# Attention on one core: the collected value products leave PSUM through VectorE in place of ScalarE

## The chip, the cores and the metric

One core of a Trainium2 chip runs the whole kernel. The metric is the device time of that core in microseconds, the median of the runs; lower is better.

## What is computed

The input is 16 images of 1024 tokens with 64 channels. A token-mixing layer comes first, then attention with a distance effect, then a routed feed-forward layer, with a layer norm behind the last two. The part that this document is about is the attention, with 8 heads of 8 channels; cut to what matters:

```python
scores = einsum('bhqd,bhkd->bhqk', q, k) / sqrt(dk)
p_ = softmax(where(mask, scores, -1e32)) * mask            # causal
distcum, disttotal = cumsum(p_, -1), p_.sum(-1, keepdims=True)
dist = sqrt(clip((disttotal - distcum) * pos, 0))          # pos = |i - j|
effect = clip(exp(dist * -softplus(gammas)), 1e-5, 1e5)
p = softmax(where(mask, scores * effect, -1e32)); p[:, :, 0, :] = 0
out = einsum('bhqk,bhkd->bhqd', p, v)
```

So each row of scores goes through two softmaxes, with a running sum between them.

## The kernel before

Three phases follow one another: a token phase, the attention phase (`attention_phase`, from L514), and a channel phase. The change touches the attention phase alone.

*Tiling.* A **group** is one image and two heads; there are 64 (`NSTEP`). A group has 16 **units** (`UNITS`), 8 query blocks of 128 rows for each of its two heads, in the order 7, 0, 6, 1, 5, 2, 4, 3. Because of the causal mask a unit's width runs from 128 to 1024 keys: 1024, 128, 896, 256, 768, 384, 640, 512, twice per group. Eight units are called a half-group here; their widths are the same in each, so the trace repeats after a half-group.

*Staging.* The work is a hand-written software pipeline. Time goes in **slots**, 16 per group, and each stage handles the unit that entered so many slots before (constants at L42 to L46). `at(i, c, s, delay)` gives the group and unit of a stage in slot s. Within a slot each engine runs its own stages in the order in which its step function writes them, and semaphores connect the engines:

- TensorE (`pe_step`, L653): second scores of the unit 10 slots back (`pe_back`, which waits for VectorE's weigh of the unit before, as `s2` is single), transposes of the unit 12 back (`pe_transposes`, into `tp`), each followed by the value products of the tile two before (`pe_values`, into `op`), then for every fourth unit `pe_rows` (L624), and at last the first scores of the unit that enters (`pe_front`, into one of two `s1`).
- ScalarE (`act_step`, L674): exponentials of the transposed tiles (L684, `pt`), **the copy of `op` into `ot` (L689)**, a square root by exponential (L694), the effect (L698), two logarithms (L703), and the first exponential (L708, in `s1`).
- VectorE (`dve_step`, L712): the weigh (L720: effect times second scores, with the row maximum), the copy of the finished rows into `o` (L730), the row maximum of the first scores (L735), the running sum (L744, the scan) and two small operations on the totals (L748, L749, `most`).
- GpSimd (`pool_step`, L752): shift (L759), clip (L765) and the product with the distance (L770).
- SyncE loads the next group's `qs`, `ks` and `vals` and stores `o` (`sp_step`, L784).

*The value products.* `op` is one PSUM bank of 128x512 f32. The value products of four units lie side by side in it, each spread over up to four row strips. When the fourth unit is done (u % 4 == 3), the bank is copied to one of two `ot` in SBUF; TensorE then adds the strips up with four matmuls against `fold` (`pe_rows`, L632, into a free corner of `tp`), and VectorE copies the result to `o` one slot later (L730). The copy is issued at stage delay `OUT` = 14, so for u = 3, 7, 11, 15 it falls into slots 1, 5, 9 and 13. In slots 1 and 9 VectorE's row maximum is the 1024-wide one, in slots 5 and 13 the 768-wide one. Three waits go with it:

```python
                    act.wait_ge(sem("products"), m.n * NT + tiles_of(u)[-1] + 1)   # L688, before the copy
                pe.wait_ge(sem("ot"), m.n * NQ + u // 4)                           # L616, next four units' first products
            pe.wait_ge(sem("ot"), m.n * NQ + q + 1)                                # L626, before pe_rows
```

*Order around it.* On TensorE, the last products of the four units are issued in the slot before the copy's, ahead of that slot's `pe_front`. In the copy's own slot TensorE does second scores and the transposes of a first tile, and then waits for `ot`, in `pe_values` and in `pe_rows`. The order of stages inside each step function is written by hand; no planner sets it. The step of a group is unrolled; a hardware loop (`Fori`, L804) runs four groups per turn, 15 turns, with three steps written out before it and three behind.

Of the kernel before, what the change touches and what calls it, by code (L numbers as in the profile page):

```python
# [37 lines left out]
NT = len(TILES)  # L38
# [7 lines left out]
OUT, ROWS, KEEP = 14, 14, 15  # L46
# [18 lines left out]
def first(m):  # L65
    return isinstance(m.n, int) and m.n == 0
# [6 lines left out]
def tiles_of(u):  # L73
    return [k for k, tile in enumerate(TILES) if tile[0] == u]


def rows_bank(q):

    return (tiles_of((4 * q + 5) % NU)[-1] + 1) % 2


def alone(eng, sem):

    eng.sem_inc(sem("passed"), 1)
# [429 lines left out]
def attention_phase(nc, a, st, hold):  # L514
# [5 lines left out]
    with ExitStack() as c:  # L520
# [3 lines left out]
        def sem(n):  # L524
            if n not in names:
                names[n] = c.enter_context(nc.semaphore("b_" + n))
            return names[n]
# [9 lines left out]
        ot = [sb(f"ot{i}", [P, 512]) for i in range(2)]  # L537
# [5 lines left out]
        op = c.enter_context(nc.psum_tensor("op", [P, 512], F32))  # L543

        def group(i, c):


            if isinstance(i, int) and not 0 <= PER * i + c < NSTEP:
                return None
            return Group(i * PER + c, c % 2, i * (PER // 2) + c // 2, c % HP)  # L550

        def at(i, c, s, delay):

            d, u = divmod(s - delay, NU)
            return group(i, c + d), u

        def span(m, u, k0=0, k1=None):

            lo = START[u] + 1
            return xe[m.p][:, lo + k0:lo + (WIDTH[u] if k1 is None else k1)]  # L560

        def behind(m, u):

            return xe[m.p][:, START[u]:START[u] + WIDTH[u]]

        def limit(m, u):
            h = m.s * G + UNITS[u][0]
            return par[:, 1, h:h + 1]

        def rate(m, u):  # L570
            h = m.s * G + UNITS[u][0]
            return par[:, 0, h:h + 1]

        def whole(m, u):

            return xe[m.p][:, START[u]:START[u] + WIDTH[u] + 1]

        def totals(m, u):

            return xe[m.p][:, START[u]:START[u + 1] + 1:START[u + 1] - START[u]]  # L580

        def two(m, u):

            return xe[m.p][:, START[u]:START[u + 1] + WIDTH[u + 1] + 1]
# [89 lines left out]
        def act_step(act, i, c):  # L674
            for s in range(NU):
                m, u = at(i, c, s, EXP2)
                if m:

                    for k in tiles_of(u):
                        n = TILES[k][2]  # L680
                        act.wait_ge(sem("transposed"), m.n * NT + k + 1)
                        if not first(m) or k >= NPT:
                            act.wait_ge(sem("products"), m.n * NT + k - NPT + 1)
                        act.activation(pt[k % NPT][:, 0:n * P], tp[k % 2][:, 0:n * P], ACT.Exp, scale=-1.0).then_inc(sem("exp2"), 1)  # L684
                m, u = at(i, c, s, OUT)
                if m and u % 4 == 3:

                    act.wait_ge(sem("products"), m.n * NT + tiles_of(u)[-1] + 1)  # L688
                    act.copy(ot[u // 4 % 2][:], op[:]).then_inc(sem("ot"), 1)  # L689
                m, u = at(i, c, s, ROOT)  # L690
                if m and u % 2 == 0:

                    act.wait_ge(sem("log"), m.n * NU + u + 2)
                    act.activation(two(m, u), two(m, u), ACT.Exp, scale=0.5).then_inc(sem("root"), 1)  # L694
                m, u = at(i, c, s, EFFECT)
                if m and u % 2 == 0:
                    act.wait_ge(sem("root"), m.n * (NU // 2) + u // 2 + 1)
                    act.activation(two(m, u), two(m, u), ACT.Exp, scale=rate(m, u)).then_inc(sem("effect"), 1)  # L698
                m, u = at(i, c, s, LOG)
                if m and u % 2 == 0:  # L700
                    for v in (u, u + 1):
                        act.wait_ge(sem("clipped"), m.n * NU + v + 1)
                        act.activation(whole(m, v), whole(m, v), ACT.Ln, scale=rtot[:, m.p, v:v + 1], bias=tiny[:, 0:1]).then_inc(sem("log"), 1)  # L703
                m, u = at(i, c, s, EXP)
                if m:

                    act.wait_ge(sem("negmax"), m.n * NU + u + 1)
                    act.activation(s1[u % 2][:, 0:WIDTH[u]], s1[u % 2][:, 0:WIDTH[u]], ACT.Exp,  # L708
                                   bias=negmax[:, m.p, u:u + 1]).then_inc(sem("exp1"), 1)


        def dve_step(dve, i, c):  # L712
            for s in range(NU):
                m, u = at(i, c, s, WEIGH)
                if m:

                    dve.wait_ge(sem("effect"), m.n * (NU // 2) + u // 2 + 1)
                    dve.wait_ge(sem("scores2"), m.n * NU + u + 1)
                    alone(dve, sem)
                    dve.tensor_tensor_reduce(out=span(m, u), in0=span(m, u), in1=s2[:, 0:WIDTH[u]], scale=1.0, scalar=-3.4e38,  # L720
                                             op0=ALU.mult, op1=ALU.max, accum_out=max2[:, m.p, u:u + 1]).then_inc(sem("weighted"), 1)
                m, u = at(i, c, s, KEEP)
                if m and u % 4 == 3:

                    q = u // 4
                    dve.wait_ge(sem("rows"), m.n * NQ + q + 1)
                    if q == 0:
                        dve.wait_ge(sem("o_stored"), m.n * 16 + 1)
                    pairs = o[:, UNITS[u][0], :].rearrange("p (a w) -> p a w", a=4)
                    dve.tensor_copy(pairs[:, 0:4:3, :] if q % 2 == 0 else pairs[:, 1:3, :],  # L730
                                    tp[rows_bank(q)][:, 0:4 * VW].rearrange("p (a w) -> p a w", a=2)).then_inc(sem("o"), 1)
                m, u = at(i, c, s, MAX)
                if m:
                    dve.wait_ge(sem("scores1"), m.n * NU + u + 1)
                    dve.tensor_reduce(negmax[:, m.p, u:u + 1], s1[u % 2][:, 0:WIDTH[u]], AX.X, ALU.max,  # L735
                                      negate=True).then_inc(sem("negmax"), 1)
                m, u = at(i, c, s, SCAN)
                if m:

                    old, _ = at(i, c, s, SCAN + 2 * NU)  # L740
                    if old:
                        dve.wait_ge(sem("transposed"), old.n * NT + tiles_of(u)[-1] + 1)
                    dve.wait_ge(sem("exp1"), m.n * NU + u + 1)
                    dve.tensor_tensor_scan(behind(m, u)[:, ::-1], s1[u % 2][:, 0:WIDTH[u]][:, ::-1],  # L744
                                           zero[:, 0:1].to_broadcast([P, WIDTH[u]]), 0.0, ALU.add, ALU.add).then_inc(sem("scan"), 1)
                    if u % 2 == 1:
                        dve.wait_ge(sem("scan"), m.n * NU + u + 1)
                        dve.reciprocal(rtot[:, m.p, u - 1:u + 1], totals(m, u - 1))  # L748
                        dve.tensor_scalar(most[:, m.p, u - 1:u + 1], totals(m, u - 1), limit(m, u), None, ALU.mult).then_inc(sem("rtot"), 1)  # L749
# [60 lines left out]
        with nc.Block() as block:  # L810
# [17 lines left out]
            @block.vector  # L828
            def _(dve):

                for p in range(2):
                    for g in range(G):
                        dve.memset(qs[p][g][D:KP, :], 0.0).then_inc(sem("pads"), 1)
                        dve.memset(ks[p][g][D:KP, :], 0.0).then_inc(sem("pads"), 1)
                    for u in range(NU):
                        dve.memset(xe[p][:, START[u] + WIDTH[u]:START[u] + WIDTH[u] + 1], 0.0).then_inc(sem("cleared"), 1)
                dve.memset(zero[:], 0.0).then_inc(sem("cleared"), 1)
                dve.memset(tiny[:], TINY).then_inc(sem("cleared"), 1)
                dve.memset(op[:], 0.0).then_inc(sem("cleared"), 1)

                dve.sem_inc(sem("weighted"), 1)
                dve.wait_ge(sem("cleared"), 2 * NU + 3)
                steps(dve, dve_step)

            @block.scalar
            def _(act):

                act.preload_act_table_set("natural_log_exp_and_others")
                act.wait_ge(sem("cleared"), 2 * NU + 3)
                steps(act, act_step)  # L850
# [455 lines left out]
```

## Time and profile before

| what | us |
|---|---|
| median of 3 runs (lowest, highest) | 4298.01 (4287.84, 4309.74) |
| the profiled execution's own time | 4301.38 |
| its span in the profile | 4299.3 |
| busy over the span: TensorE, VectorE, ScalarE, GpSimd | 3461.0, 3515.4, 3530.6, 2894.8 |
| mean granted TensorE clock (1 is full) | 0.845 |

Busy time counts each engine's own instructions. An average over the span mixes three phases; the attention phase takes the stretch from about 560 to 4000 us. In a timeline line the first number is the start, the second the time recorded for the instruction; the next instruction of the same engine often starts before that time is over. Brackets give the idle time before an instruction and the instruction that ended it.

### The profile page before, as it was taken

What the parts mean: (1) busy time and instruction counts of PE and PEld (TensorE: products, weight loads), DVE (VectorE), ACT (ScalarE), POOL (GpSimd) and SP (SyncE); (2) the same over time, 40 slices, a digit from 0 to 9 for tenths busy, and PEclk for the clock granted to TensorE, in tenths of its full rate; (3) what the DMA queues carried; (4) which work ended last, traced back from release to release, by engine and by line L of the source; (5) the groups of instructions that cost most, each with busy time, mean ns of one, the idle gap of its engine ahead of it and who ended that gap; (6) DMA issues with size and microseconds to landing.
All of it is one profiled execution on the core that took longest, in us unless ns stands there. A gap on an engine that the chain in (4) does not pass through costs nothing. (4 is left out here: it accounts for less than half of the span.)

```text
span 4299.3 us, 85756 instructions
## 1 busy us (share of the span) xinstructions
PE 3461.0 (81%) x24768; PEld 1715.5 (40%) x24768; DVE 3515.4 (82%) x6167; ACT 3530.6 (82%) x5175; POOL 2894.8 (67%) x3124
## 2 busy tenths in 40 slices
PE   6888758878787878888878787878787878888798
PEld 2333224444444434444444443444444444444443
DVE  5676678888888988888888888888898888888476
ACT  1222269999999999999999999999999999999444
POOL 0101168888787888887878788878787878888100
PEclk9999968888888888887778888887788878888899
DMA  2222200000000000000000000000000000000121
GB/s 95 62 59 62 52 27 16 15 16 15 16 15 16 15 16 15 16 15 16 15 16 15 16 15 16 15 16 15 16 15 16 15 16 15 16 15 9 35 53 35
DMA packets 90057, 102.65 MB, mean 24 GB/s; under 512 B 25792, under 2 KB 58944, under 8 KB 89024
## 3 DMA queue, kind: packets, MB, share of 16 engines
q1 hardware_dynamic: 89536, 96.64, 8.1%
q8 instruction: 212, 3.47, 0.3%
q14 instruction: 309, 2.53, 0.2%
HBM read 66.20 MB, written 30.41 MB: 22 GB/s over the span
## 5 line engine op out<-in xcount | busy, mean ns | idle before, releaser
L770 POOL TENSOR_TENSOR xe<-xe,pos 128x1024 f32<-128x1024 f32 (+7 forms) x1024 | 1348.7, 1317 | 167.4 <-DVE xe L744 156.5
L744 DVE TENSOR_TENSOR_SCAN xe<-s,zero 128x1024 f32<-128x1024 f32 (+7 forms) x1024 | 1378.5, 1346 | 12.4 <-ACT s L708 10.8
L594 PE MATMUL s<-ks,qs 96*128 96x512 bf16 (+3 forms) x3072 | 965.1, 385 | 505.9 <-DVE max L720 301.0
L646 PE MATMUL tp<-ident,xe 128*128 128x128 f32 x4608 | 996.9, 336 | 112.2 <-ACT pt L684 103.0
L765 POOL TENSOR_SCALAR xe<-xe,most 128x1024 f32<-128x1024 f32 (+7 forms) x1024 | 759.7, 742 | 398.4 <-DVE most L749 397.5
L735 DVE TENSOR_REDUCE negmax<-s 128x1 f32<-128x1024 f32 (+7 forms) x1024 | 771.4, 753 | 245.4 <-PE s L595 236.7
L708 ACT ACTIVATE s<-s,negmax 128x1024 f32<-128x1024 f32 (+7 forms) x1024 | 787.8, 769 | 127.3 <-DVE negmax L735 126.8
L703 ACT ACTIVATE xe<-xe,tiny,rtot 128x1025 f32<-128x1025 f32 (+7 forms) x1024 | 862.2, 927 | 0.0
L720 DVE CUSTOM_DVE_ANT_0 xe<-xe,s 128x1024 f32<-128x1024 f32 (+7 forms) x1024 | 754.7, 737 | 88.6 <-issue 82.2
L759 POOL TENSOR_SCALAR xe<-xe,max 128x1024 f32<-128x1024 f32 (+7 forms) x1024 | 764.6, 747 | 72.5 <-DVE max L720 72.4
L684 ACT ACTIVATE pt<-tp 128x512 f32<-128x512 f32 (+3 forms) x1536 | 763.6, 552 | 46.2 <-PE tp L646 25.2
L619 PE MATMUL op<-pt,vals 128*9 128x128 f32 x9216 | 719.8, 314 | 75.1 <-ACT ot L689 74.1
L646 PEld LDWEIGHTS tp<-ident,xe 128*128 128x128 f32 x4608 | 615.4, 169 | 412.1 <-issue 195.7
L698 ACT ACTIVATE xe<-xe,par 128x1154 f32<-128x1154 f32 x512 | 677.6, 1323 | 0.0
L594 PEld LDWEIGHTS s<-ks,qs 96*128 96x128 bf16 x3072 | 259.8, 111 | 974.9 <-DVE max L720 500.2
L694 ACT ACTIVATE xe<-xe 128x1154 f32<-128x1154 f32 x512 | 635.7, 1242 | 0.0
L595 PE MATMUL s<-maskb,identb 128*128 128x128 bf16 x2048 | 498.7, 247 | 0.0
L619 PEld LDWEIGHTS op<-pt,vals 128*9 128x9 f32 x9216 | 177.0, 90 | 413.5 <-issue 254.8
L632 PEld LDWEIGHTS tp<-fold,ot 128*128 128x128 f32 x2048 | 277.3, 210 | 61.2 <-issue 60.3
L632 PE MATMUL tp<-fold,ot 128*128 128x9 f32 x2048 | 301.0, 275 | 0.7 <-ACT ot L689 0.7
L595 PEld LDWEIGHTS s<-maskb,identb 128*128 128x128 bf16 x2048 | 225.3, 110 | 173.6 <-issue 92.7
L223 POOL TENSOR_TENSOR rest<-qk,part 128x1024 f32<-128x1024 f32 x16 | 34.1, 2129 | 326.4 <-DVE part L271 326.4
(140 smaller groups left out, 2456.5 us busy)
## 6 DMA issues: line engine op xcount, KB each, us to landing
qs<-qk_parts SPq DMA_DIRECT2D x384, 48.0 KB
ks<-qk_parts SPq DMA_DIRECT2D x384, 48.0 KB
qk_parts<-part SPq DMA_DIRECT2D x96, 128.0 KB, 2.2
xT<-in_xT SPq DMA_DIRECT2D x32, 256.0 KB, 3.7
value_rows<-va SPq DMA_DIRECT2D x64, 72.0 KB, 1.6
vals<-value_rows SPq DMA_DIRECT2D x64, 72.0 KB, 1.8
attended_rows<-o SPq DMA_DIRECT2D x64, 72.0 KB, 1.6
os<-attended_rows SPq DMA_DIRECT2D x16, 288.0 KB, 2.9
```

The lines of the kernel that those rows point to most:

```text
L594: pe.matmul(dst[:, lo:hi], q, ks[m.p][g][:, lo:hi], start=True, stop=hi < w)
L619: last = pe.matmul(op[32 * i:32 * i + VW, (u % 4) * P:(u % 4 + 1) * P], vals[m.p][:, j, g * VW:(g + 1) * VW], pt[k % NPT][:, i * P:(i + 1) ...
L646: last = pe.transpose(tp[k % 2][:, i * P:(i + 1) * P], span(m, u, (j0 + i) * P, (j0 + i + 1) * P), ident[:])
L684: act.activation(pt[k % NPT][:, 0:n * P], tp[k % 2][:, 0:n * P], ACT.Exp, scale=-1.0).then_inc(sem("exp2"), 1)
L703: act.activation(whole(m, v), whole(m, v), ACT.Ln, scale=rtot[:, m.p, v:v + 1], bias=tiny[:, 0:1]).then_inc(sem("log"), 1)
L708: act.activation(s1[u % 2][:, 0:WIDTH[u]], s1[u % 2][:, 0:WIDTH[u]], ACT.Exp, bias=negmax[:, m.p, u:u + 1]).then_inc(sem("exp1"), 1)
L720: dve.tensor_tensor_reduce(out=span(m, u), in0=span(m, u), in1=s2[:, 0:WIDTH[u]], scale=1.0, scalar=-3.4e38, op0=ALU.mult, op1=ALU.max, ac ...
L735: dve.tensor_reduce(negmax[:, m.p, u:u + 1], s1[u % 2][:, 0:WIDTH[u]], AX.X, ALU.max, negate=True).then_inc(sem("negmax"), 1)
L744: dve.tensor_tensor_scan(behind(m, u)[:, ::-1], s1[u % 2][:, 0:WIDTH[u]][:, ::-1], zero[:, 0:1].to_broadcast([P, WIDTH[u]]), 0.0, ALU.add, ...
L759: pool.tensor_scalar(span(m, u), span(m, u), -1.0, max2[:, m.p, u:u + 1], ALU.mult, ALU.add).then_inc(sem("shifted"), 1)
L765: pool.tensor_scalar(span(m, u), span(m, u), most[:, m.p, u:u + 1], 0.0, ALU.min, ALU.max).then_inc(sem("clipped"), 1)
L770: pool.tensor_tensor(span(m, u), span(m, u), pos[:, T - WIDTH[u]:T], ALU.mult).then_inc(sem("far"), 1)
```

## The change

The copy of `op` into `ot`, with its wait for the products, is taken out of ScalarE's step, where it stood between the exponentials of the transposed tiles and the square root. It is put into VectorE's step, behind the weigh (L720) and ahead of the row copy (L730), the row maximum (L735) and the scan. It is in the same slots, with the same wait; the semaphore `ot` is now raised by VectorE.

```diff
@@ act_step
                         act.activation(pt[k % NPT][:, 0:n * P], tp[k % 2][:, 0:n * P], ACT.Exp, scale=-1.0).then_inc(sem("exp2"), 1)
-                m, u = at(i, c, s, OUT)
-                if m and u % 4 == 3:
-
-                    act.wait_ge(sem("products"), m.n * NT + tiles_of(u)[-1] + 1)
-                    act.copy(ot[u // 4 % 2][:], op[:]).then_inc(sem("ot"), 1)
                 m, u = at(i, c, s, ROOT)
@@ dve_step
                     dve.tensor_tensor_reduce(out=span(m, u), in0=span(m, u), in1=s2[:, 0:WIDTH[u]], scale=1.0, scalar=-3.4e38,
                                              op0=ALU.mult, op1=ALU.max, accum_out=max2[:, m.p, u:u + 1]).then_inc(sem("weighted"), 1)
+                m, u = at(i, c, s, OUT)
+                if m and u % 4 == 3:
+
+                    dve.wait_ge(sem("products"), m.n * NT + tiles_of(u)[-1] + 1)
+                    dve.tensor_copy(ot[u // 4 % 2][:], op[:]).then_inc(sem("ot"), 1)
                 m, u = at(i, c, s, KEEP)
```

## Rows read from the trace of the kernel before

**Rows 1.** A stretch: length, busy PE, PEld, DVE, ACT, POOL; clock, DMA share, GB/s.

```profile
2000.00:3000.00 1000.00, 813.71 (x6127) 418.42 (x6126) 863.53 (x1571) 955.73 (x1417) 823.82 (x898) 0.81 0.05 15
```

**Rows 2.** Waits, 1000 to 3800 us: total us, times, longest us.

```profile
PE s L594 <- DVE max L720: 256.7, 416, 6.7
DVE negmax L735 <- PE s L595: 182.8, 200, 1.8
DVE o L730 <- PE tp L632: 93.2, 97, 2.1
ACT s L708 <- DVE negmax L735: 87.9, 120, 2.8
PE tp L646 <- ACT pt L684: 82.7, 145, 1.1
DVE xe L720 <- issue: 72.2, 13, 6.2
PE op L619 <- ACT ot L689: 61.4, 155, 0.6
DVE xe L744 <- ACT s L708: 7.6, 33, 0.3
```

**Rows 3.** Line 689, the copy on ScalarE, and who waited for it, whole span.

```profile
L689 ACT COPY ot<-op x256: 585/604/820, 604.6 to 3998.9; 128x512 f32<-128x512 f32 x128
...
  PE op L619: 74.1, 187
```

**Rows 4.** VectorE's row maxima by shape, 1000 to 3800 us: busy, mean ns, idle before.

```profile
L735 DVE TENSOR_REDUCE negmax<-s 128x1 f32<-128x1024 f32 x104 | 127.3, 1224 | 44.6 <-PE s L595 42.3
...
L735 DVE TENSOR_REDUCE negmax<-s 128x1 f32<-128x768 f32 x104 | 99.1, 953 | 55.4 <-PE s L595 54.4
...
L735 DVE TENSOR_REDUCE negmax<-s 128x1 f32<-128x512 f32 x104 | 71.2, 684 | 1.2 <-PE s L595 0.9
```

**Rows 5.** Timeline of ScalarE: a copy and the instruction behind it.

```profile
2005.70 0.60 ACT L689 COPY ot<-op 128x512 f32<-128x512 f32 x1
2006.17 1.20 ACT L694 ACTIVATE xe<-xe 128x1154 f32<-128x1154 f32 x1
```

**Rows 6.** Lines 749 and 730 on VectorE, whole span: ns min/median/max.

```profile
L749 DVE TENSOR_SCALAR most<-xe,par x512: 205/234/1136, 564.6 to 3974.8; 128x2 f32<-128x2 f32 x171
...
L730 DVE COPY o<-tp x256: 188/194/199, 608.3 to 4000.7; 128x36 f32<-128x36 f32 x128
```

**Rows 7.** Timeline of three half-groups in a row, 2025 to 2105 us.

```profile
2032.63 0.41 PE L619 MATMUL op<-pt,vals 128*9 128x128 f32 x8 [0.63 <-ACT ot L689]
...
2034.06 0.20 DVE L730 COPY o<-tp 128x36 f32<-128x36 f32 x1 [0.97 <-PE tp L632]
...
2038.19 0.82 DVE L735 TENSOR_REDUCE negmax<-s 128x1 f32<-128x640 f32 x1 [0.81 <-PE s L595]
...
2040.59 0.69 DVE L735 TENSOR_REDUCE negmax<-s 128x1 f32<-128x512 f32 x1
...
2041.19 1.48 DVE L744 TENSOR_TENSOR_SCAN xe<-s,zero 128x640 f32<-128x640 f32 x1
...
2044.79 1.22 DVE L735 TENSOR_REDUCE negmax<-s 128x1 f32<-128x1024 f32 x1 [1.40 <-PE s L595]
...
2052.61 1.09 DVE L735 TENSOR_REDUCE negmax<-s 128x1 f32<-128x896 f32 x1 [0.91 <-PE s L595]
...
2061.18 0.20 DVE L730 COPY o<-tp 128x36 f32<-128x36 f32 x1 [0.96 <-PE tp L632]
...
2074.33 2.29 DVE L744 TENSOR_TENSOR_SCAN xe<-s,zero 128x1024 f32<-128x1024 f32 x1 [0.24 <-ACT s L708]
...
2085.38 0.96 DVE L735 TENSOR_REDUCE negmax<-s 128x1 f32<-128x768 f32 x1 [1.71 <-PE s L595]
...
2099.55 0.20 DVE L730 COPY o<-tp 128x36 f32<-128x36 f32 x1 [0.29 <-PE tp L632]
...
2104.04 1.09 DVE L735 TENSOR_REDUCE negmax<-s 128x1 f32<-128x896 f32 x1 [0.58 <-PE s L595]
```

## The prediction

> **What bounds the kernel now.** I read the stretches first. The attention stage runs from about 560 to 4000 us, and in a thousand microseconds of it ScalarE is busy 956, VectorE 864, TensorE 814 and GpSimd 824 [rows 1]. A reader should see that ScalarE is nearly full but not quite, and that VectorE stands 9 points behind. The stage is 64 groups, so 128 half-groups of 8 units with two copies each: 256 copies [rows 3]. Two of them in a row take 51.4 us (2052.61 to 2104.04 [rows 7]).
>
> Then the waits, which say who is late [rows 2]. ScalarE waits 88 us for VectorE's row maximum. VectorE waits 183 us for first scores, 93 us for the rows that TensorE folds out of `ot`, and hardly ever for ScalarE. TensorE waits 257 us for VectorE's weigh, 83 us for ScalarE's `pt`, and 61 us for the copy itself. So the ring that sets the pace is mostly VectorE to TensorE and back: a weigh ends, TensorE does the next slot (second scores, transposes, values, first scores), and VectorE takes the maximum of what comes out. ScalarE is the pacemaker only in some half-groups: it starts each of many half-groups late, because it waited for a maximum, and then runs full. Another 72 us of VectorE's idle time, in 13 lumps, are at the loop's turn, where the profile shows no releaser [rows 2]; 15 such turns stay as they are.
>
> **The change, part by part.** *Removed from ScalarE.* The copy lasts 604 ns in the median [rows 3], but the next instruction starts 0.47 us after it (2005.70 to 2006.17 [rows 5]). 256 x 0.47 = 120 us of ScalarE's time go. Only where ScalarE is the last to arrive is that worth anything.
>
> *Added to VectorE.* No copy of this shape from PSUM stands on VectorE. The nearest row is its own row maximum over 128x512 from PSUM: 684 ns mean [rows 4], the next instruction 0.60 us behind the start (2040.59 to 2041.19 [rows 7]). Bounds: 0.47 us (what the same copy costs ScalarE) to 0.68 us (the whole record, nothing overlapped). I take 0.60, as the engine and the source are the same: 256 x 0.60 = 154 us, between 120 and 174.
> The Trainium skill's VectorE: DVE Perf Modes (section The TRN2 errata) prices a PSUM-to-SBUF operation at 120 cycles plus one per element on VectorE and 172 plus one at ScalarE's 1.2 GHz; as an estimate that is 0.66 us against 0.57 us, so this rule speaks against the move, and by it the sum below would be some 15 us higher.
>
> *The copy's wait.* It waits for the products of unit u. TensorE issues them before the first scores of the same slot, and the maximum right behind the copy waits for those scores anyway. So the wait adds nothing, but the copy's 0.60 us is queued ahead of the row copy (`o`), the maximum and the scan, and ScalarE's first exponential and GpSimd's work wait for these. The weigh stands ahead of it, so TensorE's second scores are not held up in that slot.
>
> *First place, ahead of the 768-wide maximum.* VectorE idles there or one slot later in nearly every half-group: it waits for the 768-wide maximum (55 us in the window [rows 4]) or for the row copy (93 us, 97 times, about 0.96 each [rows 2]). In the three half-groups shown, the cover is 0.97, 0.96 and 1.71 us [rows 7]. So the copy is covered in all three. And `ot` is ready earlier: TensorE now waits 0.63 us for it at 2032.63 [rows 7], and 74 us in all [rows 3]. Where the row copy was what VectorE waited for, 0.96 of wait turns into 0.60 of work, a gain of 0.36: two in three half-groups, 0.72 per three.
>
> *Second place, ahead of the 1024-wide maximum.* Here the wait comes in lumps: 45 us in 104 half-groups [rows 4]. Of the three shown, one has 1.40 us (2044.79), which covers the copy. One has nothing there, but 0.24 us behind it, for ScalarE (2074.33), which no longer is late: exposed 0.36. One has 0.29 us at the row copy (2099.55): exposed 0.31 [rows 7]. Together 0.67 lost per three.
>
> *ScalarE's relief.* TensorE's wait of 83 us for `pt` and of 61 us for `ot` in the window [rows 2] shrinks further where ScalarE runs full, as everything behind a copy comes 0.47 us sooner. For `pt` that lies between 0 and 83 us; I take 12, because most half-groups start with ScalarE waiting for VectorE [rows 2], so it comes at the same time as before.
>
> *Sum.* 128 half-groups are 42.7 triples: 42.7 x (0.67 - 0.72) = -2 us, and -12 us: -14 us. The token and channel phases don't change. The profiled execution took 4301.4 us (span 4299.3), 3.4 above the median of 4298.0; 4301.4 - 14 = 4287, in terms of the median 4284. About 0.5% is what a measurement of this kernel can tell from no change, here 21 us, so the forecast is **no difference that can be told, with a lean to faster**.
>
> **The rivals.**
> *ScalarE is the bound.* Then the 120 us come off nearly whole: 4298 - 120 = 4178. For: 956 of 1000 busy. Against: VectorE would need 864 + 154/3.44 = 909 of the old thousand (a stage of 3.44 thousand), and ScalarE 956 - 35 = 921, in a thousand cut to 965, with all its 276 us of waits for TensorE nearly gone. Chance 0.10.
> *The fold comes earlier and the chain follows.* TensorE's 74 us behind the copy [rows 3] come off whole, since both copies are covered: 4298 - 74 = 4224; half of it, 4261, is as likely. For: TensorE is in the ring, and a wait of 0.63 us in it delays first scores by as much. Against: the second place has cover in one of three. Chance 0.24.
> *VectorE becomes the bound (the slower side).* The place is the second copy, ahead of the 1024-wide maximum, in half-groups without a lump: all of its 128 x 0.60 = 77 us is exposed, and the first place gives nothing back: 4298 + 77 = 4375. Half of it exposed gives 4336. It decides where VectorE's work (864 plus 45 of a thousand [rows 1]) plus the waits for first scores that no copy covers (0.81 us ahead of a 640-wide maximum, 0.91 and 0.58 ahead of 896-wide ones [rows 7]) passes the old length. Against: the earlier `ot`. Chance 0.22. Both copies exposed, 154 us, gives 4452: chance 0.03.
> *The copy is held up by GpSimd.* VectorE's small SBUF operation `most` lasts 205 ns at least, 234 in the median and up to 1136; the row copy from PSUM stays within 188 to 199 [rows 6]. If the new copy behaved like the first, 0.1 us more each would be 26 us (4310), and one of 0.9 us now and then puts it past 4319. The row copy, same operation and source, is nearest, so chance 0.03.
> The Trainium skill's SBUF — State Buffer (section Who interferes with whom) says that copies in a two-port mode and GpSimd lock each other out of a shared port pair, which would be this rival; it ties that to operands in SBUF, and the steady 188 to 199 ns agrees that a PSUM source stays out of it.
> *It does nothing at all*: the copy just changes engines, under the same waits. That is inside the forecast.
>
> **How the numbers follow.** Forecast 0.38 (same); faster 0.10 + 0.24 = 0.34; slower 0.22 + 0.03 + 0.03 = 0.28. The forecast's own range is 4277 to 4319. For 8 in 10, downward I take in the whole of the second rival and part of the first, 4205; upward three quarters of the exposed second copy and the dearer copy (0.68: 20 us), 4365. The clock of TensorE is uncertain for both signs: the maximum's waits for first scores differ from 0 to 1.71 us between neighbours of equal work [rows 7], and when the work moves, these lumps move.
>
> **What would show it.** In the changed profile: VectorE's copies at about 0.68 us recorded and 0.60 to the next; its wait for the rows (93 us) down to a third; TensorE's wait for `ot` under 10 us; ScalarE's wait for the maximum up from 88 to 150 us or more, with its busy share near 920; VectorE's near 910. Wrong would be: ScalarE's waits unchanged and its share still 955 (it was the bound); the waits ahead of the 1024- and 896-wide maxima as large as before with VectorE's share at 900 (nothing covers the copy); a copy's time spread far above 0.7 us (GpSimd).

## The result, and the profile after

The changed kernel takes 4193.65 us in the median (4184.14 to 4198.67, 4 runs) beside 4303.78 us for the kernel before (4 runs): ratio 0.9747, 95% interval 0.9711 to 0.9783, about 109 us faster. The forecast was 4284 us, no difference that can be told; its range, 4205 to 4365, doesn't hold the median. Below, a ratio is made into microseconds by 4304; so the change is -109.

The profiled execution took 4184.1 us (span 4181.9). First the busy line of the page and one stretch of the attention phase (columns as in [rows 1]), of the changed kernel:

```profile
PE 3430.4 (82%) x24768; PEld 1686.2 (40%) x24768; DVE 3615.8 (86%) x6423; ACT 3409.7 (82%) x4919; POOL 2895.1 (69%) x3124
```

```profile
2000.00:3000.00 1000.00, 824.94 (x6320) 422.04 (x6321) 927.63 (x1696) 952.35 (x1390) 850.49 (x925) 0.84 0.05 16
```

ScalarE lost 121 us of busy time, yet its share of the stretch went only from 956 to 952, since the stage got shorter too; VectorE went from 864 to 928 [rows 1]. The forecast had 921 and 909 of the old thousand. Counted that way, with the busy sums spread over the old 3.44 thousand, ScalarE came out at 956 - 121/3.44 = 921 and VectorE at 864 + 100/3.44 = 893: its busy time rose by 100 us (3515.4 to 3615.8), less than the 154 forecast for the copies.

The waits of the changed kernel, same window and columns as [rows 2] (lines of ScalarE and the weigh moved up by 5: L715 is the weigh, L703 the first exponential, L693 the effect; L721 is the copy, now VectorE's):

```profile
PE s L594 <- DVE max L715: 252.5, 476, 4.1
...
DVE negmax L735 <- PE s L595: 115.9, 175, 1.2
PE tp L646 <- ACT pt L684: 97.6, 180, 1.1
ACT s L703 <- DVE negmax L735: 93.6, 123, 1.4
...
DVE xe L715 <- ACT xe L693: 22.8, 7, 3.6
DVE ot L721 <- PE op L619: 21.6, 32, 1.3
...
DVE xe L715 <- issue: 17.1, 6, 3.0
...
DVE o L730 <- PE tp L632: 3.8, 9, 1.1
```

Against [rows 2]: VectorE's wait for the folded rows went from 93 to 4 us, its wait for first scores from 183 to 116, and TensorE's 61 us of waiting behind the copy are gone (no such line is left). ScalarE waits as much for the maximum as before. VectorE's own copy waits 22 us for the products, which the prediction had put at nothing. And the 72 us at the loop's turn, one lump in each of 13 turns, are 40 us in 13 (17.1 and 22.8), though the change does not touch the loop's turn.

The copy itself, by VectorE's groups in the same window (columns as in [rows 4]):

```profile
L721 DVE COPY ot<-op 128x512 f32<-128x512 f32 x217 | 148.5, 684 | 21.6 <-PE op L619 21.6
L735 DVE TENSOR_REDUCE negmax<-s 128x1 f32<-128x1024 f32 x108 | 131.1, 1214 | 5.9 <-PE s L595 5.2
...
L735 DVE TENSOR_REDUCE negmax<-s 128x1 f32<-128x896 f32 x108 | 117.8, 1091 | 49.5 <-PE s L595 48.8
...
L735 DVE TENSOR_REDUCE negmax<-s 128x1 f32<-128x768 f32 x109 | 102.8, 943 | 0.1
L735 DVE TENSOR_REDUCE negmax<-s 128x1 f32<-128x640 f32 x109 | 89.6, 822 | 53.0 <-PE s L595 53.0
```

Over the whole span, line 721 and who waited for it:

```profile
L721 DVE COPY ot<-op x256: 677/685/692, 603.8 to 3882.4; 128x512 f32<-128x512 f32 x128
...
  PEld op L619: 5.8, 21
```

It lasts 684 ns in the mean, as long as the row maximum of the same shape [rows 4]. The waits ahead of the 768- and the 1024-wide maximum, 55 and 45 us [rows 4], are 0 and 6: the two places where the copy now stands have no idle time left. Those ahead of the 896- and 640-wide ones stay, about half a microsecond each.

How the first place looks now, in the timeline of the changed kernel:

```profile
2094.73 1.08 ACT L684 ACTIVATE pt<-tp 128x512 f32<-128x512 f32 x2
2094.91 0.08 DVE L715 DVE_READ_ACCUMULATOR2_ANT max<- 128x1 f32 x1
2094.91 0.68 DVE L721 COPY ot<-op 128x512 f32<-128x512 f32 x1
...
2095.38 0.33 PE L646 MATMUL tp<-ident,xe 128*128 128x128 f32 x1
2095.51 0.94 DVE L735 TENSOR_REDUCE negmax<-s 128x1 f32<-128x768 f32 x1
2095.65 0.41 PE L619 MATMUL op<-pt,vals 128*9 128x128 f32 x8
2095.68 1.18 ACT L689 ACTIVATE xe<-xe 128x1154 f32<-128x1154 f32 x1
...
2095.98 1.06 PE L632 MATMUL tp<-fold,ot 128*128 128x9 f32 x8
```

The reader should see that the copy starts with the end of the weigh, beside ScalarE's exponentials and not behind them; TensorE finishes its transpose at 2095.7 and goes straight on with the products, where it stood still for 0.63 us before (2032.63 [rows 7]).

### The profile page after: what moved, and what is told of

It is laid out like the page before. It is cut to its first block and busy times, and to the rows that moved or that the text cites. A ratio compares the mean times of both kernels' runs of the same rounds, so it can differ in the third digit from the quotient of the medians.

```text
span 4181.9 us, 85831 instructions
## 1 busy us (share of the span) xinstructions
PE 3430.4 (82%) x24768; PEld 1686.2 (40%) x24768; DVE 3615.8 (86%) x6423; ACT 3409.7 (82%) x4919; POOL 2895.1 (69%) x3124
## 5 line engine op out<-in xcount | busy, mean ns | idle before, releaser
L646 PE MATMUL tp<-ident,xe 128*128 128x128 f32 x4608 | 985.2, 333 | 120.6 <-ACT pt L684 112.8
L735 DVE TENSOR_REDUCE negmax<-s 128x1 f32<-128x1024 f32 (+7 forms) x1024 | 768.0, 750 | 152.3 <-PE s L595 149.8
L703 ACT ACTIVATE s<-s,negmax 128x1024 f32<-128x1024 f32 (+7 forms) x1024 | 761.9, 744 | 138.8 <-DVE negmax L735 137.8
L698 ACT ACTIVATE xe<-xe,tiny,rtot 128x1025 f32<-128x1025 f32 (+7 forms) x1024 | 848.8, 901 | 0.0
L715 DVE CUSTOM_DVE_ANT_0 xe<-xe,s 128x1024 f32<-128x1024 f32 (+7 forms) x1024 | 755.2, 738 | 51.5 <-ACT xe L693 27.4
L646 PEld LDWEIGHTS tp<-ident,xe 128*128 128x128 f32 x4608 | 605.8, 167 | 416.5 <-ACT pt L684 203.8
L684 ACT ACTIVATE pt<-tp 128x512 f32<-128x512 f32 (+3 forms) x1536 | 738.1, 528 | 39.6 <-PE tp L646 25.3
L693 ACT ACTIVATE xe<-xe,par 128x1154 f32<-128x1154 f32 x512 | 663.8, 1297 | 0.0
L594 PEld LDWEIGHTS s<-ks,qs 96*128 96x128 bf16 x3072 | 243.4, 106 | 978.9 <-DVE max L715 520.0
L689 ACT ACTIVATE xe<-xe 128x1154 f32<-128x1154 f32 x512 | 622.7, 1216 | 0.0
L632 PE MATMUL tp<-fold,ot 128*128 128x9 f32 x2048 | 285.5, 267 | 0.8 <-DVE ot L721 0.8
L632 PEld LDWEIGHTS tp<-fold,ot 128*128 128x128 f32 x2048 | 261.9, 200 | 58.3 <-issue 35.4
```

The lines of the kernel that those rows point to most:

```text
L594: pe.matmul(dst[:, lo:hi], q, ks[m.p][g][:, lo:hi], start=True, stop=hi < w)
L646: last = pe.transpose(tp[k % 2][:, i * P:(i + 1) * P], span(m, u, (j0 + i) * P, (j0 + i + 1) * P), ident[:])
```

## The experiments

**At the start of the tests** there were three readings. A: ScalarE sets the pace, and what came off it came off the time. B: the fold's input `ot` comes earlier, and TensorE's chain with it. C: the shorter stall at the loop's turn, which hangs on VectorE's instructions. "Steady" below is the mean length of a half-group away from the turns (102 of them), "turn" the excess of a half-group with a turn (14 of them), both taken from the starts of VectorE's 896-wide maxima in the one profiled execution of each kernel. Before: 25.93 and 7.09 us; the changed kernel: 25.38 and 3.98. The runs of one kernel scatter by 10 us or more about their median, which is 0.1 us a half-group, so a steady value is not better than that.

**e1: ScalarE's load put back.**

```diff
+ m, u = at(i, c, s, OUT)                                   # after.py, act_step
+ if m and u % 4 == 3:
+     act.copy(spare[:], pos[:, 0:344]).then_inc(sem("spare"), 1)
```

> The changed kernel, and ScalarE gets a dummy copy of 128x344 from SBUF to SBUF (about as long as the old one, 0.47 us from start to start) in the slots of the old copy; nothing waits for it. Theory A, ScalarE sets the pace and the 120 us that came off it are the gain: the time goes back by 80 to 115 us, to 4275-4310. Theory B, the gain is TensorE's earlier start behind the copy (74 us) and the shorter stall at the loop's turn (from 7.1 to 4.0 us a turn, 47 us in 15): the time stays within 40 us of 4194, since neither is undone.

Measured: 4228.73 us, ratio 0.9819 (0.9802 to 0.9837), -78. The dummy took 0.37 us from start to start, not 0.47, so 94 of the 120 us of load are back, and they cost 31 us. Reading A by itself falls: ScalarE's relief measures 31 us, give or take 17 by the two intervals, and by proportion the whole 120 us of load would be worth about 40 (31 x 120/94), well short of 109.

**e2: VectorE's load alone, in the kernel before.**

```diff
+ m, u = at(i, c, s, OUT)                                   # before.py, dve_step, behind the weigh
+ if m and u % 4 == 3:
+     dve.tensor_reduce(spare[:, u // 4:u // 4 + 1], pos[:, 0:512], AX.X, ALU.max).then_inc(sem("spare"), 1)
```

> The kernel before, copy still on ScalarE, and VectorE gets a dummy row maximum of 128x512 in SBUF (0.60 us to the next) where the change puts the copy; nothing waits for it. Theory A: VectorE's work is covered by its waits, so within 20 us of 4304, and the loop's turn as before. Theory C, the stall at the turn hangs on VectorE's own instruction stream: the turn costs about 4 us instead of 7, and the time falls by about 45 us to 4260. My forecast's view (the second place is exposed): about 30 to 77 us slower, 4334-4380.

Measured: 4304.66 us, 0.9996 (0.998 to 1.0011). It looks like nothing, but is two things by the profile: steady 26.24 us, 0.31 longer (VectorE's 1.2 us are covered for three quarters, 35 us in 113 half-groups), and turn 4.18 us for 7.09. Reading C is right that the turn shortens with no copy moved.

**e3 and e4: one place alone.**

```diff
- if m and u % 4 == 3:      # dve_step
+ if m and u % 8 == 7:      # e3: slots 5 and 13; e4 has u % 8 == 3: slots 1 and 9
...
+ if m and u % 8 == 3:      # act_step keeps the other copies; e4: u % 8 == 7
```

> Only the copies ahead of the 768-wide maximum (slots 5 and 13) go to VectorE, the others stay on ScalarE. My forecast's view: this is the half with cover, and gives all of the gain, 31 us or more. Theory A: half of ScalarE's 120 us comes off: 4304 - 55 = 4249, and the second place gives the other half. Theory B: TensorE's 0.63 us waits lie here, so 53 of the 74 us, 4250, and of the other half only some 20.

Measured: 4214.95 us, 0.9778 (0.9762 to 0.9795), -96, more than any of the three views had. VectorE's wait ahead of the 1024-wide maximum, where no copy stands now, is still there (1000 to 3800 us, as in [rows 4]; 45 us before):

```profile
L740 DVE TENSOR_REDUCE negmax<-s 128x1 f32<-128x1024 f32 x107 | 131.0, 1225 | 42.5 <-PE s L595 39.8
```

> Only the copies ahead of the 1024-wide maximum (slots 1 and 9) go to VectorE, the others stay on ScalarE. My forecast's view: exposed, slower by 30 us or more, 4334. Theory A: half of ScalarE's 120 us comes off, 4249. Theory B: TensorE's waits of 0.20 us in these slots, 21 us, come off: 4283. Whichever of the two halves shortens the stall at the loop's turn tells where that part comes from.

Measured: 4287.31 us, 0.9941 (0.9921 to 0.996), -25; steady 26.28 us, 0.35 longer than before, turn 4.53; its profiled run, 4307.38 us, was the slowest of its ten, so these two are high. Both kernels shorten the turn (e3's is 4.1 us). Less the turn's share (28 us by e11; 46 and 38 by the profiles of e3 and e4), e3 is a gain of 50 to 68 us, and e4 a loss of 3 to 13, no more than its interval and e11's allow for nothing. Reading A's equal halves are wrong. TensorE still waits 52 us for ScalarE's copies in e4 and VectorE 85 us for the rows (waits, 1000 to 3800 us):

```profile
DVE negmax L740 <- PE s L595: 156.3, 230, 1.9
...
DVE o L735 <- PE tp L632: 85.1, 112, 1.9
...
PE op L619 <- ACT ot L689: 51.9, 84, 0.6
```

**e5: the instruction without its length.** e2 with `pos[:, 0:2]`.

> The kernel before, copy on ScalarE, and VectorE gets a dummy row maximum of two columns where the change puts the copy: the instruction without its length. e2 (the same with 512 columns) cut the stall at the loop's turn from 5.2 to 3.0 us. If the stall hangs on the instruction being there, it is 3 us here too, half-groups away from the turn stay at 25.9 us, and the time falls by some 35 to 45 us to 4265. If the stall shortened because VectorE had more work to do, it stays at 5 us and the time at 4305.

Measured: 4283.96 us, 0.9939 (0.9918 to 0.996), -26; turn 4.23 us; steady 26.13, so the half-groups did not stay at 25.9. The turn doesn't ask for more work, only for the changed instructions. The steady value is 0.2 us above that of the kernel before, or 23 us in 113 half-groups; but the median is only 2 us above e11's, which has the shorter turn and nothing else, so whether so short an instruction lengthens a half-group stays open.

**e9: no copy at all.** The kernel before without L689 and the waits for `ot` in L616 and L626; `ot` is filled with ones before the loop, so the attention's output is left out.

```diff
+ dve.memset(ot[0][:], 1.0).then_inc(sem("cleared"), 1)
+ dve.memset(ot[1][:], 1.0).then_inc(sem("cleared"), 1)
```

> The kernel before without the copy: ot is filled with ones once, nothing waits for it, the attention's output is left out so. ScalarE loses 120 us as in the change, VectorE gains nothing, TensorE never waits for ot. The stall at the turn should stay at 5 us, as VectorE's loop is the old one. Away from the turn: theory A (ScalarE's 120 us come off) 25.0 us a half-group, theory B (ScalarE's relief is worth only what e1 gave, 0.25, and the fold's earlier start 0.5 to 0.6) 25.1; the changed kernel has 25.38, so VectorE's copies would cost it 0.3 as in e2. The time then is 4304 - 113 x 0.85 = about 4208.

Measured: 4144.44 us, 0.9613 (0.9581 to 0.9645), -167; steady 25.08, which lies as near to reading A's 25.0 as to B's 25.1 and decides nothing between them. VectorE's copies, with the waits for them, cost the changed kernel 58 us. The turn was 4.25 us, against what was expected: VectorE's loop was the old one, and still it was short.

**e10: `ot` late again.** e1, but VectorE's copy raises `moved`, and ScalarE's dummy waits for that and raises `ot`.

```diff
- act.copy(spare[:], pos[:, 0:344]).then_inc(sem("spare"), 1)
+ act.wait_ge(sem("moved"), m.n * NQ + u // 4 + 1)
+ act.copy(spare[:], pos[:, 0:344]).then_inc(sem("ot"), 1)
```

> e1 (VectorE copies, ScalarE has a dummy of the old length in the old slots), but now the dummy waits for VectorE's copy and it alone raises ot, so TensorE hears of it as late as in the kernel before. Theory B, the earlier ot is the larger part of the gain away from the turn: half-groups go from e1's 25.63 to 26.2 us, the time from 4229 to 4290-4300. If the earlier ot is worth little: within 15 us of 4229.

Measured: 4293.98 us, 0.9968 (0.9947 to 0.9989), -14; 64 us more than e1, give or take 12 by the intervals. The loads of all engines are those of e1. TensorE's matmuls, which hardly waited for `ot` in e1's profile (0.8 us), wait again (line 689 of e10, who waited for it, whole span; ScalarE's own wait for VectorE's copy is in it too, and may carry some of the 64):

```profile
its engine sat idle before it (us, times) until:
  DVE ot L726: 25.8, 41
who waited for it (us, times):
...
  PE op L620: 61.0, 116
```

**e6: the copy one step later**, behind the maximum.

```diff
- (copy behind the weigh)       # dve_step
+ (the same five lines)         # between MAX and SCAN
```

> The changed kernel with VectorE's copy one step later, behind the row maximum and ahead of the scan. The copy then does not stand ahead of a maximum that ScalarE waits for, but ot is ready 0.9 to 1.2 us later. If the earlier ot is the larger part of the gain (e10: 65 us), this loses some 20 to 60 us against 4194, to 4215-4255. If the copy's standing ahead of the maximum costs more (49 us against the kernel without a copy), it gains some 10 to 30, to 4170.

Measured: 4294.79 us, 0.9974 (0.9953 to 0.9995), -11. With both engines' loads those of the changed kernel, 98 of the 109 us are gone, more than the 20 to 60 expected. By the profile (steady 26.04, turn 5.5) about 75 of them are in the half-groups away from the turn, and about 20 at the turn, which got longer again by 1.5 us; why, no run shows. Line 736 of e6, the copy, who waited for it over the whole span:

```profile
L736 DVE COPY ot<-op x256: 671/680/692, 605.8 to 3990.7; 128x512 f32<-128x512 f32 x128
...
  PE op L619: 158.8, 235
```

TensorE's wait, 74 us with the copy on ScalarE [rows 3] and next to none in the changed kernel, is 159 us. Of all the runs this one says most: when the copy is done decides, more than which engine does it.

**e12 and e13: ScalarE's dummy in one place.** e1 with `u % 8 == 3` (slots 1 and 9) and with `u % 8 == 7` (slots 5 and 13).

> The changed kernel with ScalarE's dummy of the old length in slots 1 and 9 only. It has the load of e3 on ScalarE, but VectorE does both copies. If ScalarE's relief is worth the same in each place: half of e1's 34 us, 4211. If the relief there is what makes the two places together worth more than apart (65 us against 25 without the turn): 4225 or more, near e3's 4215 to e1's 4229.

Measured: 4212.59 us, 0.9794 (0.9768 to 0.9821), -89.

> The changed kernel with ScalarE's dummy in slots 5 and 13 only, the load of e4 on ScalarE. Equal worth in each place: 4211. If all of the relief lies in the other place: 4194.

Measured: 4204.63 us, 0.9766 (0.9739 to 0.9793), -101. So ScalarE's relief is 20 us in the second place and 8 in the first: in sum 28, near e1's 31, and about evenly spread within the intervals. They also give pairs with ScalarE loaded in the same slots (the dummy is 0.10 us shorter than the copy that it stands for, 13 us in 128): from e4 to e13 the first place's copy goes to VectorE, 0.9941 to 0.9766, **-75 us**; from e3 to e12 the second's, 0.9778 to 0.9794, **+7 us**, no more than the intervals allow for nothing.

**e11: two instructions ahead of the loop.** The kernel before with nothing else:

```diff
+ dve.memset(spare[:, 0:1], 0.0).then_inc(sem("spare"), 1)   # before the loop
+ dve.memset(spare[:, 1:2], 0.0).then_inc(sem("spare"), 1)
```

> The kernel before with two more small memsets of VectorE ahead of its loop, and nothing in the loop changed. In e9 the loop of VectorE was the old one but for two memsets ahead of it, and the stall at the turn was 3 us all the same; so the stall may hang on where the loop lies in VectorE's instructions. Then: 3 us a turn, half-groups as before (25.9 us), and the time falls by 35 to 45 us, to about 4265. If it was something else in e9: 5 us a turn and 4305.

Measured: 4273.0 us, 0.9934 (0.9909 to 0.9959), -28 (-39 to -18); steady 25.97 us as before, turn 4.62. The first weigh behind the turn, by shape, 1000 to 3800 us; the kernel before:

```profile
L720 DVE CUSTOM_DVE_ANT_0 xe<-xe,s 128x384 f32<-128x384 f32 x104 | 57.0, 548 | 72.2 <-issue 72.2
```

and e11, with nothing in the loop changed:

```profile
L721 DVE CUSTOM_DVE_ANT_0 xe<-xe,s 128x384 f32<-128x384 f32 x106 | 58.1, 548 | 39.7 <-issue 20.5 <-ACT xe L699 19.2
```

The instruction queues of the page say what a turn fetches (packets, MB, share); the kernel before:

```profile
q8 instruction: 212, 3.47, 0.3%
q14 instruction: 309, 2.53, 0.2%
```

and the changed kernel:

```profile
q8 instruction: 212, 3.47, 0.4%
q14 instruction: 296, 2.42, 0.2%
```

13 packets fewer in 15 turns, and 14 fewer in e11 (295): about one a turn. So with two small instructions ahead of the loop less is fetched, and the stall falls from about 5.6 us (72.2 in 13 turns) to 3.1 (39.7 in 13). That the packet is what the stall waits for is likely, but not shown; the changed kernel and e6 have the same 296 packets and turns of 4.0 and 5.5 us.

**e7: fewer turns.** The changed kernel with `PER = 12` and 5 turns for 15, the odd groups written out behind the loop.

> The changed kernel with 12 groups per turn of the hardware loop, so 5 turns for 15; the work is the same. If each turn costs some 4 us, 10 turns fewer are worth 40 us: 4154. If the longer loop stalls longer at its turn or along the way, less comes off, or the time rises.

Measured: 4160.92 us, 0.9663 (0.9635 to 0.9691), -145: 36 us better than the changed kernel, the best version here that computes everything. It is near the 40 us that were expected of 10 turns fewer.

## Why the prediction was wrong

By its own steps:

*The copy on VectorE*: forecast 684 ns recorded and 0.60 to the next; measured 684 and 0.60. The dearer price that was worked out from the Trainium skill's VectorE: DVE Perf Modes (section The TRN2 errata), 0.66 us, lies between the two measured numbers: near the recorded length, above what the copy takes from the engine. Nothing came of GpSimd: the copy stays within 677 to 692 ns. "The wait adds nothing" was not quite so: VectorE waited 22 us for the products; whether that cost time was not taken apart.

*"15 such turns stay as they are"*: **failed.** e11 gives -28 us for the turn with nothing else, the profiles 37 to 47. The 72 us stood in [rows 2], and were set aside since no releaser was shown. This gain belongs to no part of the change that was meant: it came as well in all four runs that give VectorE other instructions, in its loop or ahead of it, and leave the copy where it was or out (e2, e5, e9, e11).

*First place, -31 us*: **failed** in size; the sign was right, but it measured **-75** (e4 to e13). The step counted 0.36 us where VectorE waited for the rows, named TensorE's 0.63 us of waiting for `ot`, and put nothing into the sum for it. But TensorE does its stages in one order: what it saves there, the next first scores can gain. VectorE's wait for these fell by 67 us in the window, and e10 puts 64 us on the early `ot` of both places, with ScalarE's own wait in it.

*Second place, +29 us*: it measured +7 with the first place moved and ScalarE's load kept (e3 to e12), and +3 to +13 by itself (e4, less the turn), with some of ScalarE's relief in that. Three half-groups with every other wait held fixed made it too dear. With the first copy moved, the lumps ahead of the 1024-wide maximum were still there, 42 us (e3). With the second moved too they are 6, and the wait for the rows fell from 29 us to 4. The two make 61 us, near the 0.60 us of each of the window's 108 copies in this place. So the copy was covered nearly whole, where the step had it covered in one half-group of three.

*ScalarE's relief, -12 us*: mis-sized; 31 us for 94 of the 120 us (e1). It was bounded by 83 us and taken near nothing, because ScalarE waits for the maximum anyway; those waits stayed (94 us for 88), and the relief came off the time all the same.

One path through the runs, in microseconds against the kernel before: two instructions ahead of the loop -28 (e11); VectorE's work +27 (e2); the copy really moved, ScalarE's dummy 26 us shorter than the old copies, -12 (e10); `ot` early -64 (e1); the rest of ScalarE's load off -31: the changed kernel, -109 (the terms give -108 with rounding). By another path the terms are other ones: the two places (-75, +7), ScalarE (-31) and the turn (-28) make -127. They don't simply add, and what couples them was not isolated. The granted clock was 0.859 for 0.845 in the changed kernel's profile; whether that is a cause or an effect stays open. It is not the main part: runs of e3 and e12 at 0.839 to 0.843, as in the kernel before, took 4216 to 4220 us. But it may be some 30 us of the 109: among the runs of e4 one at 0.836 took 4307 us, and three at 0.853 took 4266 to 4283.

*The rivals.* The mechanism that had 0.24, the fold comes earlier and the chain follows, is the larger part; its 74 us were near the 64 of e10. The time came out near the 4178 of the other one, ScalarE is the bound, which e1 rules out as the main cause; that the time is near it is chance. The range stopped at 4205 as the two, and the turn, were never taken together. VectorE at 928 of a thousand did not make the kernel slower.

*The signs listed.* TensorE's wait for `ot` under 10 us came true; the wait for the rows fell much further than to a third; ScalarE's wait for the maximum hardly rose (94 us, where 150 or more was expected), and both shares were higher than expected, 952 and 928, as a thousand us now holds more half-groups. Of the signs of being wrong, "ScalarE's waits unchanged and its share still 955" is what the profile shows, and would have led to the wrong cause: it looks the same when the whole stage shortens by about what came off ScalarE.

## What to carry to other kernels

When a small evacuation is moved, ask who waits for its result and what that engine does next, in order: here the earlier `ot` was worth 64 us and the 0.47 us a copy of the busiest engine's time 31 to 40, and the same copy one step later gave 98 of 109 us back. Don't cost a copy on three half-groups with every other wait held fixed: what one engine waits for moves when another's order does. And before crediting a change for a gain, look at the loop's turn and the instruction queues: a version with two idle instructions ahead of the loop is the control to run.

## What was not expected of the hardware

- The stall at the turn of the hardware loop, 5.6 us on VectorE in each of 13 turns of the window, fell to 3.1 us with two memsets ahead of the loop (turn excess 7.09 to 4.62 us), with 14 instruction packets fewer in all 15 turns. On top of the change, fewer and longer turns (5 for 15) gave 36 us more.
- With the same loads on every engine, one 0.60 us copy ahead of or behind a row maximum made a difference of 98 us (e6), and TensorE's wait for it went from next to none to 159 us.
